# Graph attention: the larger of two exponentials for the first 1024 columns, three units turned by DMA, GpSimd normalises

## What was changed

- In the first 1024 columns there is no relu and no sum any more. The exponential rises, so the exponential of the leaky relu is the larger of the exponentials of its two lines: a flat one (`exp_flat`, 1024 wide, into `flat`) and a steep one (`exp_unit`, 512 wide, into PSUM). VectorE takes the maximum in PSUM (`do_larger`). `steep` is the bias of the steep line, one more small operation per tile.
- GpSimd sums three full quarters per tile; VectorE's sum of the last 512 columns is gone.
- Three units are turned by DMA instead of two; TensorE transposes five. `turn`, the source of that DMA, has one buffer instead of two. The third turned unit is multiplied one unit later.
- The normalisation moves from VectorE to GpSimd, as add of the negative mean and product; VectorE makes the negative mean.

```diff
-TURNED = 2
+TURNED = 3
+PEAKED = 2
...
-        turn = sb("turn", [P, 2, 2 * TURNED * BANK], f16)
+        turn = sb("turn", [P, 2 * TURNED * BANK], f16)
+        flat = sb("flat", [P, PEAKED * BANK], f32)
...
+        PEAK_EXP_LAG = EXP_LAG + 1
+        LARGER_LAG = PEAK_EXP_LAG + 1
...
+        def turn_free(eng, i):
+
+            if not first(i):
+                eng.wait_ge(turned_in[(i - 1) % 2], 16 * ((i - 1) // 2 + 1))
...
             def leaky(i, s, c):
-                width = HALF if c < QUARTERS - 1 else BANK
-                part = probs[:, s, HALF * c:HALF * c + width]
-                pool.wait_ge(relu_ready, QUARTERS * i + c + 1)
-                nc.gpsimd.tensor_tensor(part, part, relu[:, c % 2, 0:width], ALU.add).then_inc(leaky_ready, 1)
+                part = probs[:, s, HALF * c:HALF * c + HALF]
+                pool.wait_ge(relu_ready, QUARTERS * HEAD + (QUARTERS - 1) * (i - HEAD) + c)
+                nc.gpsimd.tensor_tensor(part, part, relu[:, c % 2, :], ALU.add).then_inc(leaky_ready, 1)
...
+            def normalise(i, s):
+                pool.wait_ge(rstd_ready, i + 1)
+                if not first(i, 2):
+                    pool.wait_ge(stored[s], 8 * (i - s))
+                settled(pool)
+                nc.gpsimd.tensor_scalar(normed[:, s, :], y[:, s, :], neg_mean[:, s:s + 1], rstd[:, s:s + 1],
+                                        ALU.add, ALU.mult).then_inc(norm_ready, 1)
...
-                        if exists(i) and not first(i, HEAD):
+                        if exists(i) and not first(i, HEAD) and c > 0:
                             leaky(i, s, c)
...
                     mix_unit(i, g)
-                    n = g - (UNITS - 3 if is_last(i) else UNITS - 2)
+                    n = g - (UNITS - 1 - TURNED if is_last(i) else UNITS - 2)
                     if 0 <= n < TURNED:
                         mix_turned(i, off % 2, n)
+                off, g = back_0(j, r, MIX_LAG + UNITS)
+                i = 2 * j + off
+                if g == 0 and exists(i) and not is_last(i):
+                    mix_turned(i, off % 2, TURNED - 1)
...
+            def exp_flat(i, s):
+
+                act.wait_ge(shift_ready, i + 1)
+                if not first(i, HEAD + 1):
+                    act.wait_ge(larger_ready, PEAKED * (i - HEAD))
+                nc.scalar.activation(flat[:, :], probs[:, s, 0:PEAKED * BANK], ACT.Exp, bias=shift[:, s:s + 1],
+                                     scale=1.0 / SCORE_SCALE).then_inc(flat_ready, 1)
...
+            def exp_unit(i, s, g):
                 wait_bank(act, i, g)
-                nc.scalar.activation(trans_ps[:, bank(i, g), :], probs[:, s, g * BANK:g * BANK + BANK], ACT.Exp,
-                                     bias=shift[:, s:s + 1], scale=1.0 / SCORE_SCALE).then_inc(turn_exp_ready, 1)
+                part = probs[:, s, g * BANK:g * BANK + BANK]
+                if g < PEAKED and not first(i, HEAD):
+
+                    act.wait_ge(steep_ready, i - HEAD + 1)
+                    bias, scale = steep[:, s:s + 1], (1.0 + KINK) / SCORE_SCALE
+                else:
+                    wait_leaky(i, g * BANK // HALF)
+                    bias, scale = shift[:, s:s + 1], 1.0 / SCORE_SCALE
+                nc.scalar.activation(trans_ps[:, bank(i, g), :], part, ACT.Exp, bias=bias,
+                                     scale=scale).then_inc(turn_exp_ready, 1)
...
                 if g < TURNED:
-                    act.wait_ge(turn_exp_ready, TURNED * i + g + 1)
-                    if not first(i, 2):
-                        act.wait_ge(turned_in[s], 8 * (i - s))
-                    out = turn[:, s, g * BANK:g * BANK + BANK]
+                    if g < PEAKED and not first(i, HEAD):
+                        act.wait_ge(larger_ready, PEAKED * (i - HEAD) + g + 1)
+                    else:
+                        act.wait_ge(turn_exp_ready, TURNED * i + g + 1)
+                    turn_free(act, i)
+                    out = turn[:, g * BANK:g * BANK + BANK]
...
-                nc.vector.tensor_tensor(part, part, relu[:, 1, BANK:HALF], ALU.add).then_inc(last_leaky_ready, 1)
+            def do_larger(j, r, g):
+
+                i = due(j, r, LARGER_LAG + g)
+                if i is None or first(i, HEAD):
+                    return
+                dve.wait_ge(flat_ready, i - HEAD + 1)
+                dve.wait_ge(turn_exp_ready, TURNED * i + g + 1)
+                out = trans_ps[:, bank(i, g), :]
+                nc.vector.tensor_tensor(out, out, flat[:, g * BANK:g * BANK + BANK], ALU.max).then_inc(larger_ready, 1)
...
+                    nc.vector.tensor_scalar(steep[:, s:s + 1], shift[:, s:s + 1], kink_bias[:, :], None,
+                                            ALU.subtract).then_inc(steep_ready, 1)
...
-                    nc.vector.tensor_scalar(normed[:, s, :], y[:, s, :], mean_var[:, s, 0:1], rstd[:, s:s + 1],
-                                            ALU.subtract, ALU.mult).then_inc(norm_ready, 1)
```

More of the change, by code:

```diff
@@ L102, in graph_attention @@
         shift = sb("shift", [P, 2], f32)
+        steep = sb("steep", [P, 2], f32)
+        neg_mean = sb("neg_mean", [P, 2], f32)
         part_sum = sb("part_sum", [P, 1], f32)
@@ L155, in graph_attention @@
         leaky_ready = sem("leaky_ready")
-        last_leaky_ready = sem("last_leaky_ready")
         max_part_ready = sem("max_part_ready")
@@ L161, in graph_attention @@
         turn_exp_ready = sem("turn_exp_ready")
+        steep_ready = sem("steep_ready")
+        flat_ready = sem("flat_ready")
+        larger_ready = sem("larger_ready")
         turned_in = [sem(f"turned_in{s}") for s in range(2)]
@@ L207, in back @@
             return (r - lag) // UNITS, (r - lag) % UNITS
[L209 to L216, removed]
         def back_0(j, r, lag):
@@ L247, in wait_probT, with due @@
                 eng.wait_ge(mixed, UNITS * (k // UNITS_T) + t + (2 if t == UNITS_T - 1 else 1))
+        def due(j, r, lag, lag_0=None):
+            t = 2 * UNITS * j + r
+            if lag_0 is not None and t == lag_0:
+                return 0
+            i, u = divmod(t - lag, UNITS)
+            return i if u == 0 and 0 <= i < TILES and (lag_0 is None or i > 0) else None
+        def turn_free(eng, i):
+            if not first(i):
+                eng.wait_ge(turned_in[(i - 1) % 2], 16 * ((i - 1) // 2 + 1))
         def is_last(tile):
@@ L293, in graph_attention @@
         EXP_LAG = 10
-        LAST_LEAKY_LAG = 11
         T_LAG = 13
+        PEAK_EXP_LAG = EXP_LAG + 1
+        LARGER_LAG = PEAK_EXP_LAG + 1
         TURN_EXP_LAG = T_LAG - 1
@@ L299, in graph_attention @@
         MIX_LAG = T_LAG + 2
-        NORM_LAG = MIX_LAG + 22
         X_RANGE_AT = (5, 9, 13)
@@ L319, in _ @@
             sp.dma_start(adj[:, 1, N // 2:N], adj_rows[1, :, 0, N // 2:N]).then_inc(adj_loaded[1], 16)
-            STORE_LAG = 6
+            STORE_LAG = 5
             TURN_LAG = 3
@@ L331, in pair @@
                     if exists(k):
-                        store(k, j - 3, s)
+                        store(k, j - 3 + s, 1 - s)
                     if exists(i - TURN_LAG):
@@ L341, in turn_tile @@
                 settled(sp)
-                sp.dma_start_transpose(turned[:, s, :, :], turn[:, s, :]).then_inc(turned_in[s], 16)
+                sp.dma_start_transpose(turned[:, s, :, :], turn[:, :]).then_inc(turned_in[s], 16)
             def store(k, a, s):
@@ L389, in leaky @@
             def leaky(i, s, c):
-                width = HALF if c < QUARTERS - 1 else BANK
-                part = probs[:, s, HALF * c:HALF * c + width]
-                pool.wait_ge(relu_ready, QUARTERS * i + c + 1)
-                nc.gpsimd.tensor_tensor(part, part, relu[:, c % 2, 0:width], ALU.add).then_inc(leaky_ready, 1)
+                part = probs[:, s, HALF * c:HALF * c + HALF]
+                pool.wait_ge(relu_ready, QUARTERS * HEAD + (QUARTERS - 1) * (i - HEAD) + c)
+                nc.gpsimd.tensor_tensor(part, part, relu[:, c % 2, :], ALU.add).then_inc(leaky_ready, 1)
             def deviation(i, s):
-                pool.wait_ge(eps_added, i + 1)
+                pool.wait_ge(eps_added, 2 * i + 2)
                 nc.gpsimd.tensor_tensor(rstd[:, s:s + 1], var_eps[:, s:s + 1], minus_half[:, :],
                                         ALU.pow).then_inc(rstd_ready, 1)
+            def normalise(i, s):
[5 more added lines that the diff above has]
+                                        ALU.add, ALU.mult).then_inc(norm_ready, 1)
             for c in range(QUARTERS):
@@ L412, in pair @@
                             make_mask(i + 1, 1 - s, c)
+                        if c == 1 and exists(i - 3):
+                            normalise(i - 3, 1 - s)
             for j in range(3):
@@ L422, in _ @@
             deviation(TILES - 1, 1)
+            normalise(TILES - 1, 1)
             pool.wait_ge(flag_ready, 1)
@@ L519, in transposes @@
             def transposes(j, r):
-                off, g = back_t(j, r, T_LAG)
```

(79 more changed lines are left out.)

## What the kernel has to compute

```python
hw = hidden[None, :, :] * W[:, None, :]
e = jnp.einsum('knd,md->knm', hw, hidden) + b[:, None, None]
e = jax.nn.leaky_relu(e, negative_slope=0.2)
alpha = jnp.where(adj == 1, e[0], NEG_INF)
...
alpha = jax.nn.softmax(alpha, axis=-1)
x = layernorm(x + alpha @ hidden)
```

## Baseline

| | |
|---|---|
| time, median of 3 runs (lowest to highest) | 462.66 us (462.05 to 462.85) |
| the profiled execution's own time, and its span | 462.39 us, 460.6 us |
| busy over the span: TensorE, VectorE, ScalarE, GpSimd | 438.3, 438.9, 416.9, 416.7 us |
| busy in 172 to 228 us: TensorE, VectorE, ScalarE, GpSimd | 56.00, 55.56, 52.82, 56.00 us of 56 |
| granted TensorE clock in that stretch | 1.00 |
| chain that ended last | TensorE 84%, VectorE 5%, issue 5% |

### Its profile

The page is one execution under the profiler, slowest core; times in us unless marked ns, Lnnn a source line. Parts: engine busy times, 40 slices in busy tenths (PEclk is TensorE's granted clock), DMA queues, the critical chain, the costliest instruction groups (busy, mean ns, idle before and its releaser), DMA issues.

```text
span 460.6 us, 11321 instructions
## 1 busy us (share of the span) xinstructions
PE 438.3 (95%) x3648; PEld 329.7 (72%) x3649; DVE 438.9 (95%) x891; ACT 416.9 (91%) x559; POOL 416.7 (90%) x294
## 2 busy tenths in 40 slices
PE   7769899999999999999999999999999999999884
PEld 6327677777777777777777777777777777777673
DVE  3989999999999999999999999999999999999983
ACT  4889799999999999999999999999999999999981
POOL 1549999999999999999999999999999999999820
PEclk9999999999999999999999999999999999999998
DMA  7983677576767865666777665667975676782220
GB/s 228 362 323 68 208 230 228 194 184 169 190 211 234 236 215 197 174 173 202 214 235 236 200 198 174 171 203 229 236 231 195 184 173 186 207 236 51 53 54 21
DMA packets 80951, 88.80 MB, mean 193 GB/s; under 512 B 68352, under 2 KB 76544, under 8 KB 76544
## 3 DMA queue, kind: packets, MB, share of 16 engines
q1 hardware_dynamic: 80224, 88.09, 63.3%
q10 hardware_dynamic: 672, 0.00, 0.1%
HBM read 69.21 MB, written 2.10 MB: 155 GB/s over the span
## 4 chain that ended last, share of the span: by engine, by line
PE 84%; DVE 5%; issue 5%; DMA 2%; ACT 2%; SPq 0%; POOL 0%; POOLq 0%; DVEq 0%; ACTq 0%
PE work_ps L545 22%; PE work_ps L528 16%; PE score_ps L482 11%; PE work_ps L547 11%; PE score_ps L491 11%; PE score_ps L483 11%; DMA x<-in_x 2%; DVE probs L917 1%; DVE probT_lo L866 1%; DVE probs L884 1%; DVE xwT_lo L815 1%; ACT probT_hi L757 0%; ACT probs L727 0%; DVE turn L866 0%; ACT work_ps L739 0%
## 5 line engine op out<-in xcount | busy, mean ns | idle before, releaser
L393 POOL TENSOR_TENSOR probs<-probs,relu 128x1024 f32<-128x1024 f32 x124 | 259.4, 2092 | 9.1 <-ACT relu L694 9.1
L386 POOL TENSOR_SCALAR mask<-adj 128x1024 bf16<-128x1024 int32 x128 | 147.3, 1152 | 14.8 <-DMA adj<-in_adj 14.8
L545 PE MATMUL work_ps<-xparts,probT_hi 128*128 128x257 f16 x768 | 149.6, 274 | 3.1 <-DVE probT_lo L866 3.1
L694 ACT ACTIVATE relu<-probs,relu_bias 128x1024 f32<-128x1024 f32 x124 | 142.0, 1145 | 0.5 <-DVE chunk_max L917 0.5
L547 PE MATMUL work_ps<-xparts,probT_lo 128*128 128x129 f16 x768 | 139.4, 218 | 0.0
L757 ACT ACTIVATE probT_hi<-work_ps 128x512 f16<-128x512 f32 x192 | 113.7, 594 | 22.4 <-PE work_ps L528 19.9
L866 DVE SCALAR_TENSOR_TENSOR probT_lo<-work_ps,probT_hi 128x512 f16<-128x512 f32 x192 | 131.0, 682 | 2.1 <-ACT probT_hi L757 1.5
L528 PEld LDWEIGHTS work_ps<-ident,probs 128*128 128x128 f32 x768 | 95.0, 141 | 35.7 <-ACT probs L727 0.4
L917 DVE CUSTOM_DVE_ANT_0 probs<-score_ps,mask,chunk_max 128x1024 f32<-128x1024 f32 x93 | 118.2, 1271 | 0.0
L528 PE MATMUL work_ps<-ident,probs 128*128 128x128 f32 x768 | 114.9, 273 | 0.2 <-DVE turn L866 0.2
L727 ACT ACTIVATE probs<-probs,shift 128x1024 f32<-128x1024 f32 x96 | 110.1, 1147 | 0.0
(11 more groups left out here) (75 smaller groups left out, 374.7 us busy)
## 6 DMA issues: line engine op xcount, KB each, us to landing
adj<-in_adj SPq DMA_DIRECT2D x30, 2048.0 KB, 7.8
adj<-in_adj SPq DMA_DIRECT2D x4, 1024.0 KB, 10.2
x<-in_x SPq DMA_DIRECT2D x4, 512.0 KB, 9.9
out<-normed SPq DMA_DIRECT2D x32, 64.0 KB, 5.5
turned<-turn SPq DMA_TRANSPOSE x32, 5.7
w_col<-in_L_gnn_W ACTq DMA_DIRECT2D x1, 2.0 KB, 4.7
b_all<-in_L_gnn_b ACTq DMA_DIRECT2D x1, 2.0 KB, 7.0
```

The source lines that it names most:

```text
L386: nc.gpsimd.tensor_scalar(mask[:, s, cols], adj[:, s, cols], -1.0, BIG, ALU.add, ALU.mult).then_inc(mask_ready, 1)
L393: nc.gpsimd.tensor_tensor(part, part, relu[:, c % 2, 0:width], ALU.add).then_inc(leaky_ready, 1)
L545: nc.tensor.matmul(mixed_ps[:, 0:2 * D + 1], hi, xparts[:, m, 0:2 * D + 1], start=begin, stop=False, skip_group_check=True)
L694: nc.scalar.activation(relu[:, c % 2, :], probs[:, off % 2, HALF * c:HALF * c + HALF], ACT.Relu, bias=relu_bias[:, :], scale=KINK).then_in ...
```

## On the chip

Change in run time: +5.4%.

The changed kernel takes 487.5 us (486.43 to 488.55, 4 runs) against 462.61 us of the kernel before: 1.0537 times as long, 95% interval 1.0513 to 1.056, so 24.9 us slower. The profiled execution itself took 488.55 us, with a span of 486.8 us, 26.2 us more than before.

A forecast was written before the change was run, and what follows sets the result against it. The prediction took TensorE, at 12.75 us a tile against about 13.2 us, as the bound, all four engines being close: 31 tiles save about 14 us, giving 449 us, raised to 453 us for hand-overs and the end; range 446 to 463 us.

The forecast's parts named there:

- TensorE should thus set the pace: Steady loop: losing four transposes (0.44 us) leaves TensorE 12.75 us a tile, the most of all engines; before, about 13.2 us.
- some 4 us taken back for all hand-overs and the end together: Whole kernel: 449 us raised to 453 us for little slack between engines and the last tile's larger transfer, perhaps 2 us.
- the very hand-over (steep exponential, maximum, high part): Between ScalarE and VectorE in each tile: claimed to have little slack; given no size of its own.
- A maximum: VectorE, two per tile: 0.68 us each, if they cost what the equally wide subtraction costs.
- the normalisation on GpSimd: Moved from VectorE, where it needed 0.99 us: put at 0.5 us or less per tile on GpSimd.
- 12.4 had been forecast: GpSimd per tile: 13.2 us less a 1.28 us sum, plus the normalisation at 0.5 us or less, about 12.4 us.
- ScalarE was put at 12.55 us: ScalarE per tile: grows from 12.45 us by a third turned exponential (0.68 us), less a halved wide exponential (0.57 us).
- the halved exponential: ScalarE: one wide exponential halved, saving 0.57 us per tile, taken as half of the relu's time.
- the 12.45 us that the sum started from: ScalarE's work per tile in the kernel before, in a steady stretch where it was busy for 94%.
- The strongest way to slower: Single turn buffer: three-unit transfer landing in 8.5 us makes the loop 13.6 us a tile, about 475 us; slower overall 0.17.

## Looking back

### Why the prediction was wrong

The prediction was 453 us (446 to 463) with a chance of 0.17 for slower; the kernel took 487.5 us.

- **The main cause of the loss is a ring of hand-overs between ScalarE and VectorE through the PSUM banks that they share.** The steep exponential of unit 0 has to be followed by a maximum on VectorE; the low part that frees the bank for the next steep exponential stood behind that maximum in VectorE's fixed order; and ScalarE had to go through its whole order before the next tile could begin the same. The ring takes 13.87 us per tile, against 13.24 us of the kernel before. With that low part moved ahead of the maximum, and nothing else altered, the kernel took 474.05 us instead of 487.5. With the wide exponential of the third quarter on ScalarE moved, besides, behind the high part of unit 2, for which VectorE had waited 0.74 us in a tile of the changed kernel, it took 461.32 us. Two changes of order with no change of work took back 26.2 us, all of the 24.9 us that the change had lost.
- **The step that failed: "TensorE should thus set the pace", at 12.75 us a tile, with some 4 us taken back for all hand-overs and the end together.** Adding up each engine's work gives the least time that a tile can take. Here each engine has a fixed order, so a tile also takes at least the way around any loop of "must come after". The prediction named the very hand-over (steep exponential, maximum, high part) and called its slack little, but sized it as noise instead of following it around one tile. It cost 0.8 us per tile: 13.87 us against 13.06 us in the run with the two orders altered. Issuing the turning transfer ahead of the store as well brought 12.91 us.
- The Trainium skill, "PSUM — Partial Sum Buffer", section "Engine vs sequencer instructions", says that the queues of ScalarE, VectorE and GpSimd are strict FIFO. The trace agrees: the low part of unit 6 started at 211.39 us, right behind the maximum (210.78 us), although the high part that it needs (209.27 us, 0.60 us long) had ended before ScalarE began the exponential (209.99 us) that the maximum waited for.
- **The costs of the engines were sized about right.** A maximum took 0.69 us against 0.68 predicted, and the normalisation on GpSimd 0.45 us against a bound of 0.5 us. GpSimd's busy time fell to 11.9 us per tile (48.03 of 56 us, times 13.87), where 12.4 had been forecast: the one mask of each tile that had run beside VectorE's 512-wide sum had taken 1.48 us, and without that sum all masks take about 1.05 us. ScalarE was put at 12.55 us; with the two orders and the transfer mended it was busy 12.8 us of each 12.91 us (55.68 of 56 us). Half of that difference is the halved exponential, 0.71 us and not 0.57; the rest lies in the 12.45 us that the sum started from, as ScalarE had been busy for 266.4 of the 280 us from 116 to 396 us before, 12.6 us a tile. TensorE, put at 12.75 us, was busy throughout those 12.91 us. So TensorE and ScalarE would have shared the lead, and that kernel took 456.94 us, inside the predicted range. That is 5.4 us less than the kernel before (462.37 us beside it), where the forecast of 453 us meant some 10 us; in the order as it stood the ring took more than that.
- **The strongest way to slower was named wrongly.** The prediction let the single buffer of the turning transfer cost 475 us, because three units might take 8.5 us to land. They landed in 4.7 us (the median). Following one tile of the changed kernel, the first high part starts at 213.35 us and the transfer is issued at 220.33 us, so with 4.7 us to land that loop is 11.7 us, well under the 13.87 us of the ring, although 2 us of it are spent behind the store. Issuing the transfer ahead of the store left the time at 487.89 us. It was a latent limit, though: with both orders mended, the same earlier issue brought 461.32 down to 456.94 us.
- **TensorE's waits were a symptom.** Its products waited in nearly every tile for y and for the row maximum, 2.9 us for each over eight tiles. With y made one unit earlier the wait for y went, but the row maximum came later for it, the wait for that grew to 7.2 us, and the kernel took 488.61 us: this moved the wait without removing it. With the two orders of ScalarE and VectorE altered, and y and TensorE's order left alone, both waits of the products were gone in the same stretch.
- **The end.** From the issue of the last `adj` load the changed kernel needed 66.4 us to the end of its span, 8.4 us more than before (58.0 us). With the two orders altered it was 59.1 us (458.3 − 399.16), and with the transfer issued earlier as well 58.2 us (453.7 − 395.53), so nearly all of that loss also goes back to the orders. How much of it is the pace of the last tiles and how much the last tile's wait for its own transfer (6.2 us on the chain of waits at the end) was not taken apart.

### What to carry to other kernels

When all engines are nearly full and each runs a fixed order, do not only add up the work of each engine: list the hand-overs that a change adds, and follow each of them around one period, through every instruction that stands ahead of it in its engine's order, until it closes; the longest loop sets the pace if it is longer than the work of the fullest engine. Where an engine's next input waits on a buffer that another engine frees, the freeing instruction should stand ahead of the new work in that engine's order. A limit that an experiment shows to be harmless may be the next one once the first is gone, so a mend that did nothing alone is worth repeating behind the one that did.

### What the runs showed of the hardware

- A transposing transfer of three units landed sooner than one of two: 4.7 us in the changed kernel, 5.7 us in the kernel before. The time goes with what else was in flight: in the changed kernel it was issued 8.0 us after a 2 MB load of `adj`, which lands in 7.7 us; before, 4.8 us after it (208.80 and 204.00 us), while the load (7.8 us) was still running. In the run with both orders altered and the transfer ahead of the store it was again 4.7 us behind the load (206.56 and 201.86 us), and three units took 6.3 us; with the transfer ahead of the store alone it was 6.05 us behind, and they took 5.1 us. That the load is the cause is read from these times; no run took the load away.
- On VectorE the 512-wide sum of two SBUF tensors had taken 1.246 us beside a busy GpSimd; the 512-wide maximum of a PSUM and an SBUF tensor took 0.693 us. The Trainium skill, "SBUF — State Buffer", section "Who interferes with whom", says that a VectorE instruction with two SBUF inputs contends with a GpSimd instruction that reads SBUF, while one with at most one SBUF input, outside the two-port modes, does not. The two numbers agree with it, and so does the other side: the GpSimd mask that overlapped the sum (202.35 and 201.68 us) took 1.48 us, the other masks 1.03 to 1.06 us. No run here set the two forms side by side with GpSimd idle.
- The normalisation of 128x128 numbers took 0.992 us on VectorE beside a busy GpSimd and 0.453 us on GpSimd. Why it was slower on VectorE, where y of the same size took 0.352 us, no run shows.
